# GpSimd's order in the first stage: scan input first, split last, and the softmax product on VectorE

## What was changed

GpSimd's list in a step becomes: scan's input, then the split. The softmax product (128x256, scaling the exponentials by one over their sum) moves to VectorE, where it stands behind the clamp and ahead of the second norm. The scan's input no longer waits for the softmax product. ScalarE's and TensorE's lists stay as they are.

```diff
@@ GpSimd
                 wait_pairs(pool, scan_step, i)
 
-                wait_pairs(pool, split_done, i - 2)
-                wait_pairs(pool, sc_ready, i - 3)
+                wait_pairs(pool, split_done, i - 3)
                 for h in range(2):
...
-            def softmax(i):
-                pool.wait_ge(sm_step, i + 1)
-                wait_pairs(pool, tr4_done, i)
-                nc.gpsimd.tensor_tensor(sc[:], exl[:], smx[:, 2, :].unsqueeze(2).to_broadcast([P, TILES, E]),
-                                        ALU.mult).then_inc(sc_ready, 1)
-
-            run_pairs(pool, ((softmax, 7), (split, 6), (scan_input, 3)))
+            run_pairs(pool, ((scan_input, 3), (split, 6)))
@@ VectorE
+            def softmax(i):
+                dve.wait_ge(sm_step, i + 1)
+                wait_pairs(dve, tr4_done, i)
+                V.tensor_tensor(sc[:], exl[:], smx[:, 2, :].unsqueeze(2).to_broadcast([P, TILES, E]),
+                                ALU.mult).then_inc(sc_ready, 1)
+
...
             run_pairs(dve, (
-                (scan_output, 4), (newton, 1, BEHIND), (clamp, 3), (lambda i: norm(i, 1, xn2, tr3_done), 5),
+                (scan_output, 4), (newton, 1, BEHIND), (clamp, 3), (softmax, 7), (lambda i: norm(i, 1, xn2, tr3_done), 5),
```

## What the kernel has to compute

```python
h = layernorm(x) * (1 + ca) + sa
conv = conv_b + sum(x_pad[:, k:k+L] * conv_w[k, 0] for k in range(4))      # of h
proj = conv @ Wp + bp;  B_t = softplus(proj[..., :64]);  C_t = tanh(proj[..., 64:])
state = decay * state + dt * B_t * u_t;  y_t = C_t * state                 # u = h @ Ws + bs
x = x + ga * (y @ Wo + bo)
h = layernorm(x) * (1 + cb) + sb
scores = softmax(h @ Wr + br)
fs = grouped_routing(scores)          # sort each expert's scores, keep the best groups
x = x + gb * (sum_e silu(h @ Wup_e + bup_e) * (h @ Wgate_e + bgate_e) * fs_e @ Wdown_e + fs @ bdown)
```

## The kernel as it stood

| | before |
|---|---|
| median of 3 runs | 908.52 us (907.65 to 908.82) |
| the profiled execution's own time | 908.04 us |
| its span | 906.2 us |
| granted TensorE clock, mean of the span | 0.913 |
| busy PE / DVE / ACT / POOL | 746.3 / 811.5 / 601.0 / 631.2 us |

### Profiler output for the unedited kernel

The page is one execution under the profiler, slowest core; times in us unless marked ns, Lnnn a source line. Parts: engine busy times, 40 slices in busy tenths (PEclk is TensorE's granted clock), DMA queues, the critical chain, the costliest instruction groups (busy, mean ns, idle before and its releaser), DMA issues.

```text
span 906.2 us, 15158 instructions
## 1 busy us (share of the span) xinstructions
PE 746.3 (82%) x3344; PEld 365.2 (40%) x3344; DVE 811.5 (90%) x1341; ACT 601.0 (66%) x1126; POOL 631.2 (70%) x563
## 2 busy tenths in 40 slices
PE   5799897599999999999999700002799999999998
PEld 3355554344444444444444300002344444444543
DVE  5999999699999999999999997996888888888874
ACT  3678888599999999999999700002354455545543
POOL 4345454389999999999999700000598898888886
PEclk9899999589999999999999955555899999999999
DMA  7410000035445544554455408500488889889840
GB/s 230 128 48 0 0 0 0 1 140 209 199 197 206 208 200 197 206 208 199 195 208 208 185 0 246 217 0 0 147 293 272 285 291 287 276 280 301 265 142 23
DMA packets 61664, 151.77 MB, mean 167 GB/s; under 512 B 6406, under 2 KB 27974, under 8 KB 61126
## 3 DMA queue, kind: packets, MB, share of 16 engines
q1 hardware_dynamic: 52646, 146.78, 45.1%
q10 hardware_dynamic: 8992, 4.71, 1.8%
HBM read 76.23 MB, written 71.30 MB: 163 GB/s over the span
## 4 chain that ended last, share of the span: by engine, by line
DVE 58%; PE 30%; issue 5%; ACT 3%; DMA 1%; POOL 1%; DVEq 1%; POOLq 0%; SPq 0%; ACTq 0%
DVE sort_a L712 9%; DVE high_banks L717 8%; DVE high_banks L715 8%; DVE sort_a L713 8%; PE low_banks L1326 6%; PE high_banks L1298 6%; PE high_banks L1303 4%; PE high_banks L1305 4%; PE high_banks L1304 4%; DVE sort_c L617 3%; DVE high_banks L723 2%; DVE high_banks L725 2%; DVE sort_a L720 1%; DVE sort_a L721 1%; DVE stat L600 1%
## 5 line engine op out<-in xcount | busy, mean ns | idle before, releaser
L310 POOL TENSOR_TENSOR sort_b<-sort_a,sort_b 128x512 f16<-128x512 f32 x192 | 227.0, 1211 | 156.2 <-ACT sort_b L1089 154.0
L510 POOL TENSOR_TENSOR h_ring<-h_ring,s_scan 128x512 f32<-128x512 f32 x256 | 326.1, 1279 | 11.8 <-ACT h_ring L1057 6.2
L1089 ACT ACTIVATE sort_b<-sort_a 128x512 f16<-128x512 f32 x192 | 113.9, 624 | 134.7 <-DVE sort_a L918 121.0
L1051 ACT ACTIVATE s_scan<-low_banks,par 128x512 f32<-128x512 f32 x256 | 175.9, 687 | 1.2 <-PE low_banks L1227 0.2
L1057 ACT ACTIVATE h_ring<-low_banks,par 128x512 f32<-128x512 f32 x256 | 175.8, 687 | 1.2 <-PE low_banks L1227 0.6
L1326 PE MATMUL low_banks<-sort_c,sel 128*128 (+1 forms) x256 | 98.0, 386 | 10.5 <-DVE sort_c L859 5.7
L1225 PE MATMUL low_banks<-h_hi,up_hi 128*128 (+1 forms) x256 | 97.7, 382 | 0.7 <-ACT scores L1032 0.7
L1226 PE MATMUL low_banks<-h_lo,up_hi 128*128 (+1 forms) x256 | 97.6, 381 | 0.0
L1227 PE MATMUL low_banks<-h_hi,up_lo 128*128 (+1 forms) x256 | 97.5, 381 | 0.0
L1225 PE MATMUL low_banks<-h_hi,gate_hi 128*128 (+1 forms) x256 | 97.5, 381 | 0.0
L1226 PE MATMUL low_banks<-h_lo,gate_hi 128*128 (+1 forms) x256 | 97.5, 381 | 0.0
(11 more groups left out here) (242 smaller groups left out, 1361.8 us busy)
## 6 DMA issues: line engine op xcount, KB each, us to landing
gated_up<-h_ring SPq DMA_DIRECT2D x128, 512.0 KB, 2.6
h_ring<-gated_up SPq DMA_DIRECT2D x32, 512.0 KB, 4.3
h_hi<-gated_up SPq DMA_DIRECT2D x32, 512.0 KB, 4.4
h_lo<-gated_up SPq DMA_DIRECT2D x32, 512.0 KB, 5.1
xres<-in_x SPq DMA_DIRECT2D x32, 128.0 KB, 2.3
up_hi<-gated_up SPq DMA_DIRECT2D x8, 512.0 KB, 4.1
up_lo<-gated_up SPq DMA_DIRECT2D x8, 512.0 KB, 5.1
gate_hi<-gated_up SPq DMA_DIRECT2D x8, 512.0 KB, 5.4
```

Of the source, the lines that this page charges most:

```text
L310: ops.tensor_tensor(act_lo[:, k % RING, :], act[:, k % RING, :], act_hi[:, k % RING, :], ALU.subtract).then_inc(done, 1)
L510: nc.gpsimd.tensor_tensor(h, h, silu_up[:, k % 4, :], ALU.mult).then_inc(gated_up, 1)
L1051: A(silu_up[:, k % 4, :], bank[k % 2][:], ACT.Silu, bias=bup_c[:, k:k + 1], scale=1.0 / W_SCALE).then_inc(silu_done, 1)
```

## Expected

The prediction took a first-stage loop through ScalarE and GpSimd as the bound, 10.31 us a step instead of 8.87: 13 x 1.44 = 19 us, plus about 2 us for weight conversions, gave 929.5 us, range 921 to 938.

## Timing with the edit

New time over old: 1.0265, so slower.

| | before | after |
|---|---|---|
| median | 908.33 us | 932.06 us (930.95 to 934.21) |
| span of the profiled execution | 906.2 us | 929.1 us |
| busy PE / DVE / ACT / POOL | 746.3 / 811.5 / 601.0 / 631.2 us | 757.5 / 810.4 / 601.2 / 617.0 us |
| granted TensorE clock, mean of the span | 0.913 | 0.899 |

The ratio is 1.0265, 95% interval 1.0245 to 1.0284: slower by 24 us. No engine but TensorE is busy for longer, and TensorE only by 11 us, with the same matmuls at a lower mean clock; the loss is waiting.

The account below looks back on a forecast made before the run.

Parts of the forecast that it names:

- The sum: First stage: 13 steps x 1.44 = 19 us, plus about 2 us for weight conversions, giving the forecast of 929.5 us.
- The predicted turn of the loop: First-stage loop through ScalarE and GpSimd, closed without slack: 10.31 us, against a step of 8.87 us before.
- four pieces of the trace before: Affine2 to affine1's end 4.47 us, take_over to scan's input 2.31, scan's input 2.33, split 1.20.
- the 13 steps: First-stage steps 6 to 18, where split, scan input and affine2 meet; each was to lose 1.44 us.
- 2 us for weight conversions: ScalarE's weight conversions in three of the 13 steps, now in the loop: about a microsecond each, partly paid already.
- The strongest case against: If affine2's wait stayed hidden, Newton's steps, unstretched by the split, could give 0.4 us a step, 903 us; faster: 0.04.

## Review

### Why the prediction was right, and where its size was off

**The main cause.** ScalarE's affine2 overwrites h2, of which there is one buffer, and must wait until GpSimd's split has read it. With the split behind the scan's input, the chain affine2, affine1, gates, scan's input, split, affine2 closes into a loop of 10.81 us in an inner step, where the inner steps before took 8.98. Changing GpSimd's order alone cost nearly the whole loss (931.1 us against 908.6, with 932.1 for the full change); giving h2 a second buffer, with the full change in place, took it all away (905.5 us).

**The direction and the cause held.** The prediction said that the split, from a free wait, moves into a loop that then sets the step. The trace after shows ScalarE waiting 2.83 us for it in the inner steps, 32.9 us in all over 12 steps.

**The sum was 929.5 us, the time 932.1.** The predicted turn of the loop was 10.31 us, put together from four pieces of the trace before. Measured in the step from 139.17 us: affine2 to take_over 4.53 us (4.47 predicted), take_over to the scan's input 2.46 (2.31), scan's input to the split 2.41 (2.33), split to the next affine2 1.41 (1.20). The term of the sum that was mis-sized is the handoffs from one operation to the next. Behind the split the sum had none: the split took 1.16 us, and affine2 began 0.25 us after it ended. GpSimd began 0.29 us after the logarithm ended (145.87), where the step taken from the trace before had 0.13; the product of the scan's input began 0.18 us after the sum that it reads, where that step had 0.08. The four pieces together were 0.50 us longer.

That the total missed by only 2.6 us is in part luck, since a second error went the other way. Eight of the 13 steps took 10.7 to 10.8 us, together 3.7 us more than the predicted turn gives for them. The other five, at both ends of the stretch, took 9.5, 10.2, 10.2, 11.9 and 10.1 us, together 1.7 us less than the sum had for them with its 2 us for weight conversions. All 13 took 138.1 us after and 116.0 before: 22.1 us more, where about 21 were predicted.

**The stage's end added 0.9 us that the prediction did not have.** From the last y to the first up product it is 19.1 us after and 18.2 before. The granted TensorE clock of this stretch was 0.50 after, its 1.2 GHz level, and 0.59 before; it had fallen between 170 and 180 us, in which TensorE was busy 5.53 of the 10 us. But with GpSimd's order changed alone the same stretch also took 19.1 us, at 0.59, so the clock isn't shown to be the cause of this 0.9 us, and the cause stays open.

**The softmax product was rightly put down as nothing for this time.** It takes 0.41 us a step on VectorE. The prediction had left out that TensorE would wait for it (15.2 us in total), but the wait is in slack: with the product moved alone, TensorE waited 12.6 us and the kernel took 907.0 us, 1.6 less than before. VectorE's busy time hardly changed (811.5 to 810.4 us): in the first stage the product added 6.7 us and the scan 4.1, while y and Newton's last two operations, no longer beside a GpSimd operation, took 13 us less.

**The strongest case against named a real cost, but the gain has mostly another source.** The prediction said that without the wait the change might give 0.4 us a step, since the split would no longer stretch Newton's steps (three short VectorE operations that refine the norms' scale). Newton's last operation before and after, 60 to 150 us (min/median/max ns), first the kernel before:

```profile
L671 DVE SCALAR_TENSOR_TENSOR rstd<-rstd x10: 161/1142/1153, 64.5 to 144.0; 128x8 f32<-128x8 f32 x9, 128x4 f32<-128x4 f32 x1
```

and the kernel after:

```profile
L670 DVE SCALAR_TENSOR_TENSOR rstd<-rstd x8: 166/167/169, 66.6 to 142.1; 128x8 f32<-128x8 f32 x8
```

An operation on eight columns took 1.14 us beside the split and 0.17 without it. One such step of the kernel before:

```profile
99.00 0.56 DVE L644 SCALAR_TENSOR_TENSOR y<-s_scan,state 128x256 f32<-128x256 f32 x1
...
99.84 1.16 POOL L492 TENSOR_TENSOR h_lo<-h,h_hi 128x512 f32 x1 [0.56 <-ACT h_hi L1020]
99.87 1.15 DVE L671 SCALAR_TENSOR_TENSOR rstd<-rstd 128x8 f32<-128x8 f32 x1
```

In exchange VectorE's scan now starts with the split; from 148.93 us it took 1.34 us instead of 0.66. By the Trainium skill, "SBUF — State Buffer", section "SBUF: two separate sides", VectorE and GpSimd contend for one shared pair of ports, which one of them holds for a whole instruction while the other is blocked, also where the VectorE operation has two inputs in SBUF and the GpSimd operation reads SBUF. These numbers agree: both VectorE operations read two SBUF operands; the split had 0.80 us left when the scan began, which was stretched by 0.68, and 1.13 us left when Newton's operation began, which was stretched by 0.98.

With the second buffer of h2, and the full change otherwise, the inner steps were 8.53 us against 8.98, 0.45 us a step as that case had it. But 0.40 of it came with the softmax product alone: with the product on VectorE and the split still ahead of the scan's input, the inner steps were 8.58 us. In that run y took 0.42 us instead of 0.57, with no GpSimd product beside it, and Newton's last operation took 0.17 us in most steps, as it started before the split did. So the move of the product, which the prediction put at nothing, is what is worth about 0.4 us a step once the loop is open; the new place of the split is not shown to be worth more than 0.05. The kernel with the second buffer gained 3.1 us (905.5 us), not the 5 to 6 that 13 such steps would give: from the first y to the last it was 4.4 us shorter, but its stage's end took 19.9 us instead of 18.2, as it also did with the product moved alone. Why the end is longer stays open.

### What to carry to other kernels

Before the order of an engine with idle time is changed, list for each of its operations which single buffer it frees and who writes that buffer next. An early reader makes such a wait free; put at the end of the step it can close a loop through engines none of which is full (here ScalarE was busy 7.1 and GpSimd 3.0 of every 10 us in the inner steps). A second buffer, or the reader kept early, keeps it open: they gave 905.5 and 907.0 us, against 932.1. When a loop is summed from parts of a trace in which it was not yet closed, add a gap for each handoff that the loop newly makes, here 0.25 us from GpSimd to ScalarE and 0.29 from ScalarE to GpSimd.

### What the runs showed of the hardware

When a VectorE and a GpSimd operation overlap, either of them can be the one that is stretched. With the split done twice, VectorE's scan took 1.33 us instead of 0.66 when a GpSimd subtraction had begun 0.37 us before it; that subtraction kept its 1.16 us, but the next one, queued right behind, took 1.54 us. In another step of the same run the scan and the second subtraction began within 0.05 us of each other, and the scan took 1.65 us and the subtraction 1.15; in a third it was the subtraction that took 1.65 us and the scan 0.66, although the subtraction began 0.04 us earlier. So a GpSimd operation in a critical loop can be lengthened by VectorE work that runs beside it. That had not been expected, and it is why doing the split twice cost 19.4 us and not 14 to 17.
